# A five-layer recurrent tanh stack: the preparation reordered, start columns and head in 16-bit halves, high halves first

**Profile.** The page is one execution under the profiler, slowest core; times in us unless marked ns, Lnnn a source line. Parts: engine busy times, 40 slices in busy tenths (PEclk is TensorE's granted clock), DMA queues, the critical chain, the costliest instruction groups (busy, mean ns, idle before and its releaser), DMA issues.

```text
span 865.0 us, 10958 instructions
## 1 busy us (share of the span) xinstructions
PE 849.9 (98%) x4007; PEld 402.4 (47%) x4007; DVE 676.9 (78%) x745; ACT 720.2 (83%) x992; POOL 6.9 (1%) x20
## 2 busy tenths in 40 slices
PE   6999999999999999999999999999999999999997
PEld 4544444444445444444445444444444544444444
DVE  6797778877897777777887878778798787778876
ACT  4489889898887989989787898989878798898983
POOL 3000000000000000000000000000000000000000
PEclk9999999999999999999999999999999999999998
DMA  4000000000000000000000000000000000000000
GB/s 131 1 1 1 1 1 0 1 25 1 1 1 12 1 1 1 1 0 25 1 1 1 13 1 1 1 1 1 1 0 1 13 1 1 0 1 1 2 1 12
DMA packets 6364, 5.61 MB, mean 6 GB/s; under 512 B 412, under 2 KB 6312, under 8 KB 6312
## 3 DMA queue, kind: packets, MB, share of 16 engines
q1 hardware_dynamic: 6144, 4.92, 1.8%
q10 hardware_dynamic: 168, 0.01, 0.0%
HBM read 3.88 MB, written 1.05 MB: 6 GB/s over the span
## 4 chain that ended last, share of the span: by engine, by line
PE 95%; DVE 2%; ACT 1%; DMA 0%; issue 0%; POOL 0%; ACTq 0%; POOLq 0%
PE ps L193 92%; PE ps L381 1%; ACT tgt L480 1%; DVE t_lo L622 1%; PE ps L295 1%; DVE t_hi L620 0%; DMA bias_rows<-in_L_rec_bs_dram 0%; PE ps L286 0%; DVE row_max L523 0%; DVE tgt L616 0%; POOL back L256 0%; DVE g L659 0%; ACT u_sb L425 0%; POOL wn_rows L250 0%; DVE xT_lo L536 0%
## 5 line engine op out<-in xcount | busy, mean ns | idle before, releaser
L480 ACT ACTIVATE tgt<-ps,bias,back 128x512 f32<-128x512 f32 x616 | 461.7, 775 | 105.5 <-PE ps L193 104.4
L622 DVE SCALAR_TENSOR_TENSOR t_lo<-tgt,t_hi 128x1024 f16<-128x1024 f32 x308 | 377.3, 1225 | 159.5 <-ACT t_hi L498 152.0
L193 PE MATMUL ps<-t_lo,w_hi 128*128 128x512 f16 x1248 | 473.7, 380 | 0.7 <-DVE t_lo L622 0.7
L193 PE MATMUL ps<-t_hi,w_hi 128*128 128x512 f16 x1248 | 473.8, 380 | 0.0
L193 PE MATMUL ps<-t_hi,w_lo 128*128 128x512 f16 x1248 | 473.7, 380 | 0.0
L193 PEld LDWEIGHTS ps<-t_lo,w_hi 128*128 128x128 f16 x1248 | 122.4, 98 | 148.9 <-DVE t_lo L622 1.6
L193 PEld LDWEIGHTS ps<-t_hi,w_lo 128*128 128x128 f16 x1248 | 122.3, 98 | 147.6 <-issue 0.7
L193 PEld LDWEIGHTS ps<-t_hi,w_hi 128*128 128x128 f16 x1248 | 122.2, 98 | 145.8 <-issue 0.8
L620 DVE TENSOR_SCALAR t_hi<-tgt 128x1024 f16<-128x1024 f32 x217 | 149.0, 687 | 4.6 <-ACT tgt L480 4.2
L480 ACT ACTIVATE tgt<-u_sb,bias 128x512 f32<-128x512 f32 x192 | 127.0, 710 | 0.0
L648 DVE SCALAR_TENSOR_TENSOR g<-tgt,g 128x1024 f32<-128x1024 f32 x99 | 120.6, 1218 | 0.6 <-ACT tgt L480 0.6
(11 more groups left out here) (71 smaller groups left out, 152.1 us busy)
## 6 DMA issues: line engine op xcount, KB each, us to landing
x_rows<-in_r_x_dram SPq DMA_DIRECT2D x4, 512.0 KB, 3.5
w_rows<-in_L_rec_Ws_dram SPq DMA_DIRECT2D x5, 256.0 KB, 5.5
out_dram<-y_sb SPq DMA_DIRECT2D x4, 256.0 KB, 2.2
w_in_rows<-in_L_rec_W_in_dram SPq DMA_DIRECT2D x1, 256.0 KB, 4.4
head_rows<-in_L_rec_W_head_dram SPq DMA_DIRECT2D x1, 128.0 KB, 5.5
b_head_all<-in_L_rec_b_head_dram SPq DMA_DIRECT2D x1, 64.0 KB, 5.1
w_scale<-in_L_rec_scales_dram ACTq DMA_DIRECT2D x1, 2.5 KB, 3.4
bias_rows<-in_L_rec_b_in_dram ACTq DMA_DIRECT2D x1, 1.0 KB
```

The source lines that it names most:

```text
L193: last = nc.tensor.matmul(out, w[:, k, cols], v[:, k, :], start=(start and k == 0 and i == 0), stop=(k == HB - 1 and i == len(ops) - 1), s ...
L480: nc.scalar.activation(tgt[l][:, parity, o, :], source, ACT.Tanh, bias=bias[:, 1 + l, o:o + 1], scale=scale).then_inc(tanh_done[l], 1)
L622: nc.vector.scalar_tensor_tensor(out=t_lo[l][:, parity], in0=t, scalar=T_UP[w], in1=t_hi[l][:, parity], op0=ALU.mult, op1=ALU.subtract).th ...
```

**Timings so far.**

| what | before |
|---|---|
| time, median of 3 runs | 869.33 us (869.33 to 869.74) |
| the profiled execution's time, its span | 866.77 us, 865.0 us |
| TensorE (PE) busy | 849.9 us, 98% |
| VectorE (DVE) busy | 676.9 us, 78% |
| ScalarE (ACT) busy | 720.2 us, 83% |
| granted TensorE clock, mean | 0.994 |
| DVE t_hi, 128 x 1024 to f16, mean | 687 ns |
| DVE t_lo, 128 x 1024 to f16, mean | 1225 ns |
| DVE first target plus h_col, 128 x 512, mean | 481 ns |

**Reference program.**

```python
x_emb = x @ W_in.T + b_in                # x 2048 x 256
Wsc = Ws * scales[:, None, None]         # five matrices of 256 x 256
h = zeros((5, 2048, 256))
for _ in range(30):
    pre = concatenate([x_emb[None], h[:-1]])
    tgt = tanh(einsum('lbi,loi->lbo', pre, Wsc) + bs[:, None, :])
    h = 0.5 * h + 0.5 * tgt
y = h[-1] @ W_head.T + b_head            # 2048 x 128
```

**Patch.** Every product takes its high-half passes first and waits for the low half behind them; inside one output block, two low passes end it. The columns are now split in 16-bit halves and made by three f16 matmuls in place of one f32 matmul, in four smaller steps, the first ahead of the first wave, the others between the products of waves 1 and 2. The copies of W1 to W4 in 32 bits are gone. W0 is transposed ahead of the bias, x between the two blocks of the product of W0 and W_in, and the powers of two of the rows are found between other VectorE work. u stays in PSUM for two waves rather than one. The preparation of the head moves to waves 6 to 9 and gains a scaling of its rows; the head's 24 matmuls per chunk are f16, and write_y gains a multiplication.

```diff
+    H4_UP = 2.0 ** (TOP - 1)
+    G_UP = 2.0 ** (TOP - 1)
+    COLUMNS = [(1, 2, 2), (1, 3, 4), (2, 3, 4), (3, 4, 4)]
+    FROM_PSUM = 2
...
-        head_hi = sb("head_hi", [P, HB, OUT], f32r)
+        head_hi = sb("head_hi", [P, HB, OUT], f16)
-        h4_hi = sb("h4_hi", [P, HB, CH], f32r)
+        h4_hi = sb("h4_hi", [P, HB, CH], f16)
...
-        def passes_of_half(out, weights_hi, weights_lo, moving_hi, moving_lo, o, k, start):
+        def passes_hi(out, weights_hi, weights_lo, moving_hi, o, k, start):
             cols = slice(o * P, (o + 1) * P)
-            ops = [(weights_hi, moving_lo), (weights_hi, moving_hi), (weights_lo, moving_hi)]
-            for i, (w, v) in enumerate(ops):
-                last = nc.tensor.matmul(out, w[:, k, cols], v[:, k, :], start=(start and k == 0 and i == 0),
-                                        stop=(k == HB - 1 and i == len(ops) - 1), skip_group_check=True)
-            return last
-
-        def passes(out, weights_hi, weights_lo, moving_hi, moving_lo, o, start):
-            for k in range(HB):
-                last = passes_of_half(out, weights_hi, weights_lo, moving_hi, moving_lo, o, k, start)
-            return last
+            nc.tensor.matmul(out, weights_hi[:, k, cols], moving_hi[:, k, :], start=(start and k == 0), stop=False,
+                             skip_group_check=True)
+            nc.tensor.matmul(out, weights_lo[:, k, cols], moving_hi[:, k, :], start=False, stop=False,
+                             skip_group_check=True)
+
+        def pass_lo(out, weights_hi, moving_lo, o, k):
+            cols = slice(o * P, (o + 1) * P)
+            return nc.tensor.matmul(out, weights_hi[:, k, cols], moving_lo[:, k, :], start=False, stop=(k == HB - 1),
+                                    skip_group_check=True)
...
-            def shared_columns(r):
-                if r == 1:
-                    pe.wait_ge(col_t, 1)
-                    pe.wait_ge(u_done, HB)
-                else:
-                    pe.wait_ge(col_g, r - 1)
-                for l in range(r + 1, LAST + 1):
+            def shared_columns(part):
+                r, first, end = COLUMNS[part]
+                pe.wait_ge(col_lo, 1 if r == 1 else part + 1)
+                if part > 0:
+                    pe.wait_ge(col_y, part)
+                for l in range(first, end + 1):
+                    if r == 1:
+                        pe.wait_ge(w_lo_done[l], 1)
                     for o in range(HB):
-                        at = (l - 1) * HB + o
+                        at, cols = (l - 1) * HB + o, slice(o * P, (o + 1) * P)
+                        out = ps[:, COL_BANK, at:at + 1]
                         for k in range(HB):
-                            last = nc.tensor.matmul(ps[:, COL_BANK, at:at + 1],
-                                                    w_full[:, l, k, o * P:(o + 1) * P],
-                                                    g_col[:, l - 2, k:k + 1], start=(k == 0), stop=(k == HB - 1))
+                            high, low = g_hi[:, r - 1, l - 2, k:k + 1], g_lo[:, r - 1, l - 2, k:k + 1]
+                            nc.tensor.matmul(out, w_hi[:, l, k, cols], low, start=(k == 0), stop=False)
+                            nc.tensor.matmul(out, w_hi[:, l, k, cols], high, start=False, stop=False)
+                            last = nc.tensor.matmul(out, w_lo[:, l, k, cols], high, start=False, stop=(k == HB - 1))
                 last.then_inc(col_mm, 1)
...
             def product_t0(c):
+                pe.wait_ge(xT_hi_done if c == 0 else xT_done, c + 1)
+                bank = SETUP_BANK if c else FIRST_T0_BANK
+                for k in range(HB):
+                    if c == 0:
+                        pe.wait_ge(w_lo_done[0], k + 1)
+                    for o in range(HB):
+                        passes_hi(ps[:, bank + o, :], a_hi, a_lo, xT_hi, o, k, True)
                 pe.wait_ge(xT_done, c + 1)
                 for o in range(HB):
                     for k in range(HB):
-                        if o == 0 and c == 0:
-                            pe.wait_ge(w_lo_done[0], k + 1)
-                        last = passes_of_half(ps[:, SETUP_BANK + o, :], a_hi, a_lo, xT_hi, xT_lo, o, k, True)
+                        last = pass_lo(ps[:, bank + o, :], a_hi, xT_lo, o, k)
                     last.then_inc(t0_mm, 1)
 
             def product_u(c):
+                for k in range(HB):
+                    pe.wait_ge(t0_hi_done, HB * c + k + 1)
+                    for o in range(HB):
+                        passes_hi(ps[:, SETUP_BANK + o, :], w_hi[:, 1], w_lo[:, 1], t0_hi, o, k, True)
                 for o in range(HB):
                     for k in range(HB):
                         if o == 0:
                             pe.wait_ge(t0_done, HB * c + k + 1)
-                        last = passes_of_half(ps[:, SETUP_BANK + o, :], w_hi[:, 1], w_lo[:, 1], t0_hi, t0_lo, o, k, True)
+                        last = pass_lo(ps[:, SETUP_BANK + o, :], w_hi[:, 1], t0_lo, o, k)
                     last.then_inc(u_mm, 1)
 
             pe.wait_ge(ident_ready, 1)
+            transpose_matrix(0)
             pe.wait_ge(bias_rows_in, 32)
             NB = (L + 1) * HB
             nc.tensor.transpose(ps[:, BIAS_BANK, 0:NB], bias_rows[:], ident[0:NB, 0:NB]).then_inc(bias_T, 1)
-            transpose_matrix(0)
-            transpose_x(0)
-            pe.wait_ge(w_full_done[0], 1)
+            pe.wait_ge(w_full_done, 1)
             pe.wait_ge(w_in_rows_in, 16)
             for i in range(HB):
                 for k in range(HB):
                     last = nc.tensor.matmul(ps[:, A_BANK + 2 * i, 0:H], w_in_rows[:, k, i * P:(i + 1) * P],
-                                            w_full[:, 0, k, :], start=(k == 0), stop=(k == HB - 1))
+                                            w_full[:, k, :], start=(k == 0), stop=(k == HB - 1))
                 last.then_inc(a_mm, 1)
+                if i == 0:
+                    transpose_x(0)
...
             transpose_matrix(2)
             transpose_matrix(3)
+            pe.wait_ge(w_lo_done[1], 1)
+            product_u(0)
             transpose_matrix(4)
-            pe.wait_ge(w_lo_done[1], 1)
-            pe.wait_ge(head_rows_in, 16)
-            for k in range(HB):
-                last = nc.tensor.transpose(ps[:, HEADT_BANK, k * OUT:(k + 1) * OUT],
-                                           head_rows[:, k * P:(k + 1) * P], ident[:])
-            last.then_inc(head_T, 1)
-            product_u(0)
-            for l in range(2, L):
-                pe.wait_ge(w_full_done[l], 1)
-            shared_columns(1)
-            for l in range(2, L):
-                pe.wait_ge(w_lo_done[l], 1)
-            pe.wait_ge(head_lo_done, 1)
+            shared_columns(0)
+
+            def transpose_head():
+                pe.wait_ge(headn_done, 1)
+                for k in range(HB):
+                    nc.tensor.transpose(ps[:, HEADT_BANK, k * OUT:(k + 1) * OUT],
+                                        headn_rows[:, k * P:(k + 1) * P], ident[:])
+                pe.wait_ge(head_diag_done, 2)
+                nc.tensor.matmul(ps[:, HEADT_BANK, HB * OUT:(HB + 1) * OUT], ones[:], head_diag[:], start=True,
+                                 stop=True).then_inc(head_T, 1)
...
-                pe.wait_ge(split_done[l - 1], m + 1)
+                pe.wait_ge(hi_part[l - 1], m + 1)
...
                 for o in range(HB):
                     if n > 0 and w not in FOLD:
                         pe.wait_ge(tanh_done[l], HB * (n - 1) + o + 1)
-                    passes(ps[:, Z_BANK[l] + o, :], w_hi[:, l], w_lo[:, l], t_hi[l - 1][:, parity],
-                           t_lo[l - 1][:, parity], o, w == 0).then_inc(mm_done[l], 1)
+                    for k in range(HB):
+                        passes_hi(ps[:, Z_BANK[l] + o, :], w_hi[:, l], w_lo[:, l], t_hi[l - 1][:, parity], o, k, w == 0)
+                    if o == 0:
+                        pe.wait_ge(split_done[l - 1], m + 1)
+                    for k in range(HB):
+                        last = pass_lo(ps[:, Z_BANK[l] + o, :], w_hi[:, l], t_lo[l - 1][:, parity], o, k)
+                    last.then_inc(mm_done[l], 1)
...
-                if c == 0 and i + 2 < LAST:
-                    shared_columns(i + 2)
+                    if (s, l) == (1, 2):
+                        shared_columns(1)
+                    elif (s, l) == (1, 3):
+                        shared_columns(2)
+                    elif (s, l) == (2, 3):
+                        shared_columns(3)
+                if s == HEADT_AT:
+                    transpose_head()
...
             def keep_u(c):
-                act.wait_ge(tanh_done[1], HB * (WAVES1 * c + 1))
+                act.wait_ge(tanh_done[1], HB * (WAVES1 * c + FROM_PSUM))
...
-                        source = ps[:, SETUP_BANK + o, :] if w == 0 else u_sb[:, o, :]
-                        scale = u_back_half[:, o:o + 1] if w == 0 else RAMP[w]
```

(252 more changed lines are left out.)

11 lines of the change are left out of this document (2 added, 9 removed).

**Outcome.** The kernel needs nearly the same time, 0.18% less.

The changed kernel takes 868.06 us (median of 18 runs, 865.84 to 869.1) against 869.33 us: ratio 0.9982, 95% interval 0.9975 to 0.9989, so 0.18% faster (the two medians alone divide to 0.9985).

The account below looks back on a forecast made before the run. TensorE, 98% busy, was taken to bound the kernel. Start 4.5, heads 3.7 and end 1.3 us saved sum to 9.5 us, 869.3 to 859.8; predicted 860 us, range 854 to 865.5 us.

Parts of the forecast that it names:

- some 0.5 to 1 us lost: Start-up, later columns: 60 f16 matmuls at about 0.055 us replace 24 f32 at 0.117, costing some 0.5 to 1 us.
- the steady waves would not feel the new order: Steady waves: the new order costs nothing, since ScalarE and VectorE keep 17% and 22% idle.
- The start, "4.5 us saved": Start-up up to the steady waves: earlier u, shorter gap to the first wave, kept clock, less column cost; 4.5 us saved.
- u would come 1.5 to 2 us earlier: Start-up: t0 and u start on high halves and row powers fill pauses, so u comes about 1.5 to 2 us earlier.
- The shorter way from the start of u's tanh to the first wave: Start-up: only adding h_col (2 x 0.48) and making t_hi (0.69) lie between tanh and wave; some 2 us saved.
- The 1.7 us of clock: First wave's 12 matmuls: if the shorter gap keeps the TensorE clock up, 1.7 us more saved.
- The heads, "about 1.2 us" each: Three heads, 24 matmuls each: f16 halves the weight load that probably limits f32r, saving about 1.2 us each, 3.7 together.
- The end, "1.3 us saved": Kernel end: last 12 head matmuls from 2.83 to perhaps 1.4 us, write_y costs 0.5, high halves first give 0.4.
- the 0.4 us for high halves first: Kernel end: taking the high-half passes first gives 0.4 us.
- The strongest way to the other side: One-column f16 matmuls keep TensorE waiting at lowered clock all start-up, f16 heads gain nothing: about 872 us; slower had 0.03.

**Why the prediction was wrong.**

The main cause of the small gain, 869.33 to 868.06 us where 860 was forecast, is a wait that the forecast did not see. Layer 4's first product stood idle for 6.2 us until VectorE had read the fourth step of the columns out of the PSUM bank that this product sums into, and its twelve matmuls then ran at the 1.2 GHz level (granted clock 0.53), 4.8 us instead of 2.6: 8.4 us in all. With that step put in a free bank alone, the kernel took 859.1 us and both losses were gone. With the bank left and only the read moved ahead of three splits in VectorE's list, the wait was 0.6 us and the time 860.3 us.

- The step that failed: the later steps of the columns were priced by their matmuls alone, at 0.055 us each, "some 0.5 to 1 us lost", and what the next product would wait for was put at nothing. The matmuls cost less than that: the 60 in 16 bits took 1.5 us (24 from 30.05 to 30.65, 24 from 34.74 to 35.35, 12 from 40.53 to about 40.83), the 24 in 32 bits between products had taken 2.5 (16 from 30.15 to 31.85 us, 8 from 37.03 to 37.84). What the steps brought were waits: 1.1 us for their own low half, 6.2 us for the read of the last. The long one could be read in the whole diff, in lines that the excerpt leaves out: the columns' bank became 7, layer 4 sums into 6 and 7, a wait for all four steps was added ahead of its first product, and VectorE's list had the fourth read behind the splits of layers 1 to 3, three times 1.9 us by the times of before (0.69 + 1.23).
- That the steady waves would not feel the new order, since ScalarE and VectorE keep 17% and 22% idle, held for the waves: apart from the three heads the stretch from 52 us on took what it had taken. But a mean share says nothing of one stretch: from 38.5 to 47.2 us VectorE had no pause, and a read put behind its splits came late.
- The start, "4.5 us saved": the first wave came 3.1 us earlier (22.8 for 25.9 us), but not as the terms said. That u would come 1.5 to 2 us earlier did not hold: its first tanh began 0.26 us earlier (20.02 for 20.28). On the way there t0's tanh began later, at 15.2 us (13.5 before), and t0's high half too, at 17.0 (16.3), and VectorE, in whose pauses the row powers were to go, had none from 12.3 to 20.4 us. The shorter way from the start of u's tanh to the first wave gave more than its 2 us: 2.75 for 5.59 us, 2.8 saved. The 1.7 us of clock were not steady: behind the same wait of 1.7 us the matmuls of the first waves were 0.43 us apart for some 3 us in the changed kernel's trace and 0.216 in that of the kernel with the free bank. There layer 2's fourth product started 3.4 us earlier than before (42.77 for 46.16 us), 1.1 us less than forecast.
- The heads, "about 1.2 us" each and "three of them 3.7": 1.3 us each, 3.9 us over the stretch. With the heads alone put back to f32r the kernel took 872.5 us. The number was right, the reason given for it (the weight load sets the pace, and f16 halves it) was in part luck: one-column f16 matmuls, with weights of the same 128 x 128 f16, started 0.025 us apart, so the 0.056 us of the f16 head is not set by the weight load, and that it comes to half of 0.11 does not follow from the halved load.
- The end, "1.3 us saved": 0.7 us in the changed kernel's trace (9.1 for 9.8 us from the last 512-column matmul on), 1.3 in that of the kernel with the free bank, whose last twelve head matmuls took 0.86 us at a clock of 0.93. In the changed kernel's trace they took 1.48 at 0.50, against 2.83 before, and the multiplication added to write_y took 0.70 back, where 0.5 was forecast; the 0.4 us for high halves first did not show as a gain of its own.
- The strongest way to the other side named waits and a lowered clock at the start-up, but set them down to one-column matmuls, together with heads that gain nothing, for 872 us. The waits came, from the bank; the heads gained.

With the wait taken away 859.1 us was measured where 859.8 was forecast, closer than the terms were. Between the two profiled executions the start gave 3.4 us, waves and heads 3.8, the end 1.3: 8.5 in all (865.0 to 856.5), against a sum of 9.5. The medians lie 10.2 us apart because the profiled execution of before lay 2.6 us below its median, that of the kernel with the free bank 0.8. So the large error was the missing wait; the start was also forecast 1.1 us too high.

Why a wait has to be there at all: the second half of layer 4's product is written over all 512 columns of bank 7, the sums of the fourth step among them, so VectorE must have read these first. The Trainium skill asks for more in "PSUM — Partial Sum Buffer", section "PSUM bank collisions raise a hardware error": two engines are to be kept apart by bank, not by address. No run here shows what happens without a guard, since each kernel keeps one.

What was not tried: the early transposes, the row powers in the pauses and the order of high halves first were not run one by one, so which of them put t0's tanh off, and how the 3.4 us of the start divide among them, stays open. Nor was the wait tried ahead of the second half of layer 4's product alone, the only half that goes to bank 7.

**What to carry to other kernels.**

When a small step is moved between large products, look for three things besides its own time: which buffer it shares with the next product, which engine must free that buffer, and how much work stands ahead of that operation in that engine's list. An operation of 0.15 us cost 8.4 us here because it stood behind three splits; a bank that nobody else needed gave it all back (859.1 us), a place ahead of the splits 7.8 us (860.3). A TensorE wait is to be priced with the half clock that may follow it: 2.2 us on top of 6.2 here, nothing on top of the 0.6 us that was left with the read moved ahead.

**What the runs showed of the hardware.**

- One-column f16 matmuls, each with its own 128 x 128 weights, started 0.025 us apart (24 from 30.05 to 30.65 us), far closer than the 0.055 us that the forecast took by scaling 0.117 us with the weight loads (98 for 208 ns); one-column f32 matmuls took 0.106 us each (16 in 1.70 us).
- With 128 moving columns an f32r matmul took 0.11 us (24 in 2.63 us) and an f16 one 0.056 us (24 in 1.34 us); with 512 columns f32r (ten from 12.12 to 14.40 us before, 0.228 us each) and f16 (0.216 us) are nearly equal. Back-to-back 128-column matmuls are 55.6 ns apart with the clock up according to the Trainium skill, "TensorE: Matmul & The Clock Gate", section "Wait — 56ns, not 53.3ns?"; the f16 heads of this trace agree with 0.056.
- What sets the 0.11 us of f32r was not separated by a run. That one column in f32 takes nearly as long (0.106 us) as 128 columns in f32r (0.11) speaks for a cost of each matmul and its weights, not of the columns, as far as f32 stands for f32r. In f16 the columns do count: 0.025 us for one, 0.056 for 128.
